# Attention in sixteen heads: ScalarE's exp one step, the transposes nine and the products with v ten steps behind the scores

## The chip, the cores and the metric

The kernel runs on one core of a Trainium2 chip. Time is device microseconds (us) of one execution, the median of several. The core has TensorE (PE in the profile; its weight loads are PEld), VectorE (DVE), ScalarE (ACT), GpSimd (POOL) and SyncE (SP, which issues the DMAs). Each takes its instructions in the order in which they were written, and they wait for each other by semaphores: `need(engine, semaphore, value)` holds that engine's queue at that place until the semaphore has the value.

## The reference

A layer norm, one attention block and a second layer norm, added to the input; 16 sequences of 512 rows of 512 numbers, 16 heads of 64, one key and value head shared by all, one extra "null" key and value taken from `cond_64`.

```python
xn = ln(x, g_norm)
q = (xn @ Wq).reshape(b, n, 16, 64).transpose(0, 2, 1, 3)
k, v = (xn @ Wkv)[..., :64], (xn @ Wkv)[..., 64:]
k, v = concat(null key, k), concat(null value, v)
sim = einsum('bhid,bjd->bhij', l2norm(q) * q_scale, l2norm(k) * k_scale) * 8 + bias
sim = where(causal or masked, -max, sim)
out = einsum('bhij,bjd->bhid', softmax(sim), v)
return x + ln(out.reshape(b, n, 1024) @ Wout, g_out)
```

The bias comes from a small network over the distance of two positions; it is made once, at the start.

## The kernel before, in words

A tile is 128 rows of x. There are 64 tiles, four to a sequence (j = 0 to 3), and tile j attends to (j+1) blocks of 128 keys, so its scores are n = 128(j+1) wide: 128, 256, 384, 512. The main part is `run`: for each tile, 16 steps h = 0 to 15, and each engine's code is a function `step(b, j, h)`, called in the same order on all. Nothing else orders the work: what a `step` writes first is first in that engine's queue.

At step h of a tile:

- TensorE transposes the probabilities of the head that is `LAG_T` steps back (line 403, results in two banks, even and odd heads). Then comes a `piece` of other work: for the next tile the transposes of x (step 1, line 338), keys and values (step 3, after the transposed null weights, line 346), q (steps 5, 6, 8, 9: line 325 to 327 with `wq_h`), the transposed keys (step 11, line 367) and the transposed q (steps 13, 15, 2, 4: line 378); for the tile before the product with Wout (steps 9 to 14, lines 325 to 327 with `wo_h`). Where the head `LAG_V` steps back is the 8th or the 16th of its tile, the product with v of those eight heads follows (line 418, (j+1) blocks: the PV burst). It needs all eight transposed heads copied. Last come the scores of head h (lines 436 and 437), in one of three banks.
- ScalarE copies even transposed heads (line 490; head 0 and head 8 wait until the burst before has read the buffer), high halves of x (495), keys and values (506), q (515) and its squares (517), and of the PV result (oT_h, line 529, at the burst's step), then does exp of a head (line 549).
- VectorE does low halves (`lo_half`, line 222): xT_l at step 2, q_l one step behind each transpose of q, oT_l one step behind the burst. It copies odd transposed heads (line 662), sums the squares (666, 670), makes q_norm (702, shared with GpSimd's 815), does the statistics and first part of the output (o_st to y, lines 722 to 729, at step 15), then adds bias and takes the smallest of head h (line 737). Behind each fourth head it does null_d (744), and den and rden (751, 753), the reciprocal of the softmax sum.
- GpSimd waits for rden, makes null_p (802) and scales the four heads of probabilities (line 806, two instructions), which the transposes wait for.

Two waits of `piece` matter below. The transposed keys at step 11 go into bank m0, which holds the squares of q's second half; so they wait for `norm2_done[1]`, VectorE's sum at step 10 (line 666). And q's first product at step 5 goes into bank m1, so it waits for `null_pT_ready`, the last thing VectorE does at step 4 before that step's score instruction.

## Time and profile before

| | us |
|---|---|
| median of 3 runs | 2221.42 |
| lowest and highest | 2220.19 to 2223.04 |
| the profiled execution's own time | 2222.24 |
| its span, first to last instruction | 2220.4 |
| mean granted TensorE clock | 0.987 |
| busy: PE, DVE, ACT, POOL | 2006.1 (90%), 1794.7 (81%), 1321.0 (59%), 1219.8 (55%) |
| scores of the first head begin, scores of the last | 124.6, 2193.4 |

Some 120 us at the start load and prepare weights and bias; the rest is the 64 tiles, 33 us each on average. A row of the timeline gives the start, the duration, the engine and line, what is written from what, and in brackets how long the engine stood idle before and who released it. A row of the waits gives the engine and what waited, whom for, the total, how often, and the longest.

### The profile page before, as it was taken

How to read it: one execution, taken by the hardware profiler on the slowest of the kernel's cores; microseconds unless marked ns; L12 is line 12 of the kernel's file. 1: busy time of each engine (PE TensorE's matmuls, PEld its weight loads, DVE VectorE, ACT ScalarE, POOL GpSimd, SP SyncE). 2: the span in 40 equal slices, each digit the busy share in tenths (PEclk: the TensorE clock that was granted, in tenths of full speed). 3: DMA queues.
4: the chain of work that ended last, by engine and by line, in shares of the span. 5: the costliest groups of instructions: out<-in, count | busy, mean ns of one | idle time of the engine just before them, and what ended most of it. 6: DMA issues, size and time to landing. Idle time of an engine off the chain costs nothing.

```text
span 2220.4 us, 39653 instructions
## 1 busy us (share of the span) xinstructions
PE 2006.1 (90%) x11320; PEld 1500.5 (68%) x11320; DVE 1794.7 (81%) x5271; ACT 1321.0 (59%) x3973; POOL 1219.8 (55%) x1552
## 2 busy tenths in 40 slices
PE   4589999999999999999999999999999999999997
PEld 1267676776777677677767777677766767676775
DVE  6468788888878888887888888788888888888885
ACT  2156566666656666665666656566666656666564
POOL 0055555565565556565565556556555655655563
PEclk9789999999999999999999999999999999999999
DMA  4200000000000000000000000000000000000000
GB/s 135 92 1 21 11 21 21 11 21 20 16 16 20 13 19 21 20 10 21 20 12 20 21 20 11 21 20 12 20 21 12 19 21 20 12 20 21 11 16 15
DMA packets 28405, 48.60 MB, mean 22 GB/s; under 512 B 4368, under 2 KB 6928, under 8 KB 28192
## 3 DMA queue, kind: packets, MB, share of 16 engines
q1 hardware_dynamic: 28192, 46.07, 6.8%
q8 instruction: 96, 1.57, 0.3%
q14 instruction: 117, 0.96, 0.1%
HBM read 29.24 MB, written 16.82 MB: 21 GB/s over the span
## 4 chain that ended last, share of the span: by engine, by line
PE 74%; DVE 15%; issue 8%; DMA 1%; ACT 1%; SPq 1%; DVEq 0%; POOL 0%; ACTq 0%
PE bank L418 13%; PE bank L325 12%; PE bank L327 12%; PE bank L326 12%; PE bank L403 9%; PE bank L436 6%; PE bank L437 5%; DVE probs L737 4%; PE bank L378 2%; DVE probs L662 2%; DVE q_l L222 2%; DVE xT_l L222 2%; DVE q_norm L702 1%; DVE null_pT L222 1%; PE bank L315 1%
## 5 line engine op out<-in xcount | busy, mean ns | idle before, releaser
L549 ACT ACTIVATE probs<-probs,neg_max 128x512 f32<-128x512 f32 (+3 forms) x1024 | 575.6, 562 | 617.7 <-DVE neg_max L737 613.8
L737 DVE CUSTOM_DVE_ANT_0 probs<-bank,bias,neg_null_s 128x512 f32<-128x512 f32 (+3 forms) x1024 | 559.1, 546 | 289.2 <-PE bank L437 240.7
L806 POOL TENSOR_TENSOR probs<-probs,rden 128x1024 f32<-128x1024 f32 (+3 forms) x512 | 642.2, 1275 | 0.0
L403 PE MATMUL bank<-ident,probs 128*128 128x128 f32 x2560 | 454.9, 276 | 21.5 <-DVE probs L662 7.7
L802 POOL TENSOR_TENSOR null_p<-null_e,rden 128x12 f32<-128x12 f32 x256 | 53.5, 209 | 686.7 <-DVE rden L753 686.6
L403 PEld LDWEIGHTS bank<-ident,probs 128*128 128x128 f32 x2560 | 318.4, 141 | 82.1 <-issue 28.5
L418 PE MATMUL bank<-probs,v 128*64 128x512 f32 x1280 | 303.7, 603 | 22.0 <-issue 22.0
L490 ACT ACTIVATE probs<-bank 128x512 f32<-128x512 f32 (+3 forms) x512 | 215.0, 420 | 146.5 <-PE bank L418 144.8
L436 PE MATMUL bank<-k_hl,q_hh 128*128 128x256 f32 (+2 forms) x768 | 292.5, 381 | 0.0
L325 PE MATMUL bank<-wq_h,xT_h 128*128 128x512 f32 x512 | 224.9, 439 | 50.1 <-DVE null_pT L222 49.7
L437 PE MATMUL bank<-k_hm,q_l 128*128 128x256 f32 (+2 forms) x768 | 260.7, 339 | 0.0
L795 POOL TENSOR_TENSOR rnorm<-norm2c,neg_half 128x8 f32<-128x8 f32 x128 | 215.7, 1685 | 81.2 <-DVE norm2c L670 81.2
L662 DVE COPY probs<-bank 128x512 f32<-128x512 f32 (+3 forms) x512 | 245.0, 479 | 3.4 <-PE bank L403 1.6
L325 PE MATMUL bank<-wo_h,oT_h 128*128 128x512 f32 x512 | 228.6, 446 | 0.0
L436 PEld LDWEIGHTS bank<-k_hl,q_hh 128*128 128x128 f32 x768 | 145.7, 190 | 95.0 <-issue 78.6
L326 PE MATMUL bank<-wq_l,xT_h 128*128 128x512 f32 x512 | 203.8, 398 | 0.0
L327 PE MATMUL bank<-wq_h,xT_l 128*128 128x512 f32 x512 | 203.5, 397 | 0.0
L327 PE MATMUL bank<-wo_h,oT_l 128*128 128x512 f32 x512 | 201.3, 393 | 0.0
L326 PE MATMUL bank<-wo_l,oT_h 128*128 128x512 f32 x512 | 201.0, 393 | 0.0
L418 PEld LDWEIGHTS bank<-probs,v 128*64 128x64 f32 x1280 | 85.2, 136 | 163.6 <-issue 163.4
L549 ACT ACTIVATION_READ_ACCUMULATOR probs<-probs,neg_max 128x1 f32 x1024 | 191.7, 187 | 0.0
L702 DVE TENSOR_TENSOR q_norm<-q_raw,rnorm 128x256 f32<-128x256 f32 x256 | 188.5, 737 | 0.0
(135 smaller groups left out, 3843.3 us busy)
## 6 DMA issues: line engine op xcount, KB each, us to landing
x_in<-in_x SPq DMA_DIRECT2D x64, 256.0 KB, 2.9
out<-y SPq DMA_DIRECT2D x64, 256.0 KB, 3.2
probs<-bias_table SPq DMA_DIRECT2D x4, 1024.0 KB, 10.1
probs<-in_L_cond_Wq SPq DMA_DIRECT2D x1, 2048.0 KB, 13.6
probs<-in_L_cond_Wout SPq DMA_DIRECT2D x1, 2048.0 KB, 14.9
bias<-in_L_cond_w SPq DMA_DIRECT2D x1, 1024.0 KB, 9.6
mask_u<-in_mask_BxS_bf SPq DMA_DIRECT2D x16, 64.0 KB, 3.0
bias<-in_L_cond_b SPq DMA_DIRECT2D x2, 256.0 KB, 6.6
```

The lines of the kernel that those rows point to most:

```text
L325: nc.tensor.matmul(dst, a_h, b_h, start=first, stop=False)
L326: nc.tensor.matmul(dst, a_h, b_l, start=False, stop=False)
L327: return nc.tensor.matmul(dst, a_l, b_h, start=False, stop=last)
L403: last = nc.tensor.transpose(pT_bank[hh % 2][:, k * P:(k + 1) * P], probs[:, s % TR, k * P:(k + 1) * P], ident[:])
L418: last = nc.tensor.matmul(o_bank[i * DH:(i + 1) * DH, :], v[:, k, :], probs[:, TR + i:TR + PR:2, k * P:(k + 1) * P], start=(k == 0), stop= ...
L436: nc.tensor.matmul(bank[:, 0:n], q_hh[:, h, :], hl, start=True, stop=False)
L437: nc.tensor.matmul(bank[:, 0:n], q_l1[:, h, :], hm, start=False, stop=True).then_inc(scores_made, 1)
L549: nc.scalar.activation(probs[:, (T * H + e) % TR, 0:n], probs[:, (T * H + e) % TR, 0:n], ACT.Exp, bias=neg_max[:, ej % 2, e:e + 1], scale= ...
L662: nc.vector.tensor_copy(probs[:, TR + hh % PR, 0:n], pT_bank[1][:, 0:n]).then_inc(pT_odd, 1)
L737: nc.vector.tensor_tensor_reduce(out=probs[:, (T * H + h) % TR, 0:n], in0=score_bank[(j * H + h) % SR][:, 0:n], in1=bias[:, h, S - n:S], s ...
L795: nc.gpsimd.tensor_tensor(rnorm[:, uj % 2, part], norm2c[:, uj % 2, part], neg_half[:, 0:8], ALU.pow).then_inc(rnorm_done, 1)
L806: nc.gpsimd.tensor_tensor(probs[:, at:at + 2, 0:n], probs[:, at:at + 2, 0:n], rden[:, qj % 2, lo:lo + 2].unsqueeze(2).to_broadcast([P, 2, ...
```

## The change

Three numbers of lag are one larger, and what hangs on the exp follows it. ScalarE's exp goes from lag 0 to lag 1 (its own step to the next), the transposes from 8 to 9, the products with v from 9 to 10. VectorE's den and rden and GpSimd's scaling for heads 4i to 4i+3 go from the step behind the fourth head to the one behind that. oT_h and oT_l follow the burst, as their places are given by `LAG_V`. Nothing is added or removed, and the steps of `piece` (x, keys, q, output) stay where they are.

```diff
-    LAG_T, LAG_V = 8, 9
+    LAG_E, LAG_T, LAG_V = 1, 9, 10
@@ ScalarE
-                eb, ej, e, there = head_at(b, j, h, 0)
+                eb, ej, e, there = head_at(b, j, h, LAG_E)
@@ VectorE (den, rden) and GpSimd (null_p, scaling)
-                qb, qj, qh, there = head_at(b, j, h, 1)
-                if there and h % QUAD == 0:
+                qb, qj, qh, there = head_at(b, j, h, LAG_E + 1)
+                if there and qh % QUAD == QUAD - 1:
```

VectorE where a tile of 512 keys gives way to one of 128 (steps 15 to 2), in the kernel before. L662 is the copy of an odd transposed head, the first one head 7:

```order
L662 COPY probs<-bank 128x512
L722 BN_STATS o_st<-bank 128x6
L729 SCALAR_TENSOR_TENSOR y<-bank,o_mv,g_out_b 128x512
L737 ISA probs,neg_max<-bank,bias,neg_null_s 128x512
L744 TENSOR_TENSOR null_d<-neg_max,neg_null_s 128x4
L222 TENSOR_TENSOR q_l<-bank,q_hh 64x512
L737 ISA probs,neg_max<-bank,bias,neg_null_s 128x128
L751 TENSOR_TENSOR den<-sums,null_e 128x4
L753 RECIPROCAL rden<-den 128x4
L222 TENSOR_TENSOR oT_l<-bank,oT_h 128x512
L662 COPY probs<-bank 128x512
```

The same place in the changed kernel:

```order
L722 BN_STATS o_st<-bank 128x6
L729 SCALAR_TENSOR_TENSOR y<-bank,o_mv,g_out_b 128x512
L737 ISA probs,neg_max<-bank,bias,neg_null_s 128x512
L744 TENSOR_TENSOR null_d<-neg_max,neg_null_s 128x4
L222 TENSOR_TENSOR q_l<-bank,q_hh 64x512
L662 COPY probs<-bank 128x512
L737 ISA probs,neg_max<-bank,bias,neg_null_s 128x128
L737 ISA probs,neg_max<-bank,bias,neg_null_s 128x128
L751 TENSOR_TENSOR den<-sums,null_e 128x4
L753 RECIPROCAL rden<-den 128x4
L222 TENSOR_TENSOR xT_l<-bank,xT_h 128x512
L222 TENSOR_TENSOR oT_l<-bank,oT_h 128x512
```

The copy of head 7, which the burst waits for, moved from ahead of the output's statistics to behind q_l. Two score instructions now stand ahead of den.

ScalarE around the second burst of the same tile (its steps 8 and 9), in the kernel before. L490 is the copy of head 0, which waits for the burst's end:

```order
L490 ACTIVATE probs<-bank 128x512
L529 ACTIVATE oT_h<-bank 128x512
L549 ACTIVATE probs,sums<-probs,neg_max 128x512
L515 ACTIVATE q_raw<-bank 128x512
L517 ACTIVATE bank<-bank 128x512
L549 ACTIVATE probs,sums<-probs,neg_max 128x512
```

And in the changed kernel (step 9):

```order
L490 ACTIVATE probs<-bank 128x512
L515 ACTIVATE q_raw<-bank 128x512
L517 ACTIVATE bank<-bank 128x512
L529 ACTIVATE oT_h<-bank 128x512
L549 ACTIVATE probs,sums<-probs,neg_max 128x512 x2
```

The burst and the second half of q now fall into one step, so q_raw and the squares stand between the copy that waits for the burst and oT_h.

## Rows read from the trace of the kernel before

**Rows 1.** Section 1 of the page: busy time, share of the span, instructions.
```profile
PE 2006.1 (90%) x11320; PEld 1500.5 (68%) x11320; DVE 1794.7 (81%) x5271; ACT 1321.0 (59%) x3973; POOL 1219.8 (55%) x1552
```

**Rows 2.** The waits: engine, what, whom for, us in total, times, longest.
```profile
PE bank L325 <- DVE null_pT L222: 49.7, 62, 1.2
PE bank L346 <- DVE xT_l L222: 37.8, 62, 0.8
PE bank L367 <- DVE norm L666: 3.7, 2, 2.1
ACT probs L490 <- PE bank L418: 144.8, 80, 3.6
```

**Rows 3.** Timeline of VectorE, from a 512-key tile to a 128-key tile.
```profile
1024.06 0.69 DVE L662 COPY probs<-bank 128x512 f32<-128x512 f32 x1
1024.66 0.69 DVE L722 BATCH_NORM_STATS2 o_st<-bank 128x6 f32<-128x512 f32 x1
...
1027.20 0.68 DVE L222 TENSOR_TENSOR q_l<-bank,q_hh 64x512 fp32r<-64x512 f32 x1
1029.21 0.35 DVE L737 CUSTOM_DVE_ANT_0 probs<-bank,bias,neg_null_s 128x128 f32<-128x128 f32 x1 [1.33 <-issue]
...
1032.00 2.12 DVE L702 TENSOR_TENSOR q_norm<-q_raw,rnorm 128x256 f32<-128x256 f32 x1
```

**Rows 4.** Timeline of TensorE, the same stretch.
```profile
1025.05 3.65 PE L418 MATMUL bank<-probs,v 128*64 128x512 f32 x16
1028.63 0.33 PE L436 MATMUL bank<-k_first,q_hh 128*128 128x128 f32 x1
...
1037.19 0.47 PE L325 MATMUL bank<-wq_h,xT_h 128*128 128x512 f32 x1 [0.78 <-DVE null_pT L222]
```

**Rows 5.** Timeline of GpSimd, the same stretch.
```profile
1030.10 3.75 POOL L806 TENSOR_TENSOR probs<-probs,rden 128x1024 f32<-128x1024 f32 x2
```

**Rows 6.** Timeline of VectorE, from a 128-key tile to a 256-key tile.
```profile
1057.43 0.28 DVE L662 COPY probs<-bank 128x128 f32<-128x128 f32 x1
1057.63 0.68 DVE L722 BATCH_NORM_STATS2 o_st<-bank 128x6 f32<-128x512 f32 x1
...
1059.76 0.68 DVE L222 TENSOR_TENSOR q_l<-bank,q_hh 64x512 fp32r<-64x512 f32 x1
```

**Rows 7.** Timeline of TensorE, the stretch of rows 6.
```profile
1057.81 1.08 PE L418 MATMUL bank<-probs,v 128*64 128x512 f32 x4 [0.18 <-issue]
1058.82 0.39 PE L436 MATMUL bank<-k_hl,q_hh 128*128 128x256 f32 x1
...
1066.78 0.47 PE L325 MATMUL bank<-wq_h,xT_h 128*128 128x512 f32 x1 [0.97 <-DVE null_pT L222]
```

**Rows 8.** Timeline of ScalarE behind the second burst of a 512-key tile.
```profile
1010.33 0.60 ACT L490 ACTIVATE probs<-bank 128x512 f32<-128x512 f32 x1 [2.45 <-PE bank L418]
1010.83 0.59 ACT L529 ACTIVATE oT_h<-bank 128x512 fp32r<-128x512 f32 x1
...
1012.44 0.58 ACT L515 ACTIVATE q_raw<-bank 128x512 f32<-128x512 f32 x1
1013.05 0.58 ACT L517 ACTIVATE bank<-bank 128x512 f32<-128x512 f32 x1
```

**Rows 9.** Timeline of TensorE, the stretch of rows 8.
```profile
1012.57 0.40 PE L436 MATMUL bank<-k_hl,q_hh 128*128 128x512 f32 x1
...
1015.76 0.27 PE L367 MATMUL bank<-ident,k_norm 128*128 128x128 f32 x1
```

**Rows 10.** Timeline of VectorE, the stretch of rows 8.
```profile
1013.92 0.69 DVE L666 TENSOR_REDUCE norm<-bank 128x8 f32<-128x512 f32 x1
1014.64 1.35 DVE L670 TENSOR_SCALAR norm2c<-norm 128x8 f32<-128x8 f32 x1
```

**Rows 11.** Windows: length, busy us and count by engine, granted clock, DMA share, GB/s.
```profile
800.00:803.40 3.40, 2.22 (x19) 1.88 (x18) 3.40 (x11) 2.75 (x9) 2.30 (x5) 1.00 0.01 2
803.40:806.90 3.50, 3.35 (x14) 2.82 (x14) 2.81 (x11) 2.71 (x11) 0.23 (x2) 0.51 0.18 11
```

More of the change, by code:

```diff
@@ L795, in step @@
                         nc.gpsimd.tensor_tensor(rnorm[:, uj % 2, part], norm2c[:, uj % 2, part], neg_half[:, 0:8], ALU.pow).then_inc(rnorm_done, 1)
-                qb, qj, qh, there = head_at(b, j, h, 1)
-                if there and h % QUAD == 0:
+                qb, qj, qh, there = head_at(b, j, h, LAG_E + 1)
+                if there and qh % QUAD == QUAD - 1:
                     T, n = tile_of(qb, qj), (qj + 1) * P
```

## The prediction

> **What bounds the kernel now.** I read the busy times first, then the waits, then the timeline of two places where one tile gives way to the next, engine by engine. TensorE is busy 2006.1 of 2220.4 us [rows 1], so most steps last as long as their matmuls. The waits say where TensorE is not the limit: almost all that it waits for in the 64 tiles is xT_l at step 3 (37.8 us, 62 times) and null_pT before q at step 5 (49.7 us, 62 times), both VectorE's. In the second half of a tile it hardly waits: 3.7 us for the squares before the transposed keys [rows 2]. So VectorE sets the pace in one stretch, from a PV burst at a tile's start to q's first product at step 5, and TensorE in the rest.
>
> In that stretch the reader is to see three things. The burst starts at 1025.05, just behind the copy of head 7 (1024.06, 0.69), and lasts until the next scores at 1028.63 [rows 3, 4]. While it runs, VectorE does the output's statistics, a score, null_d and q_l, and is idle only for the last 1.33 us before the score at 1029.21 [rows 3]. Then q_norm takes 2.12 us: it ends at 1034.12, just after GpSimd's scaling, at 1030.10 + 3.75 = 1033.85 [rows 3, 5]. From the burst's end to q's first product are 1037.19 - 1028.63 = 8.56 us [rows 4].
>
> By the Trainium skill, page "SBUF — State Buffer", section "SBUF: two separate sides", VectorE and GpSimd share one pair of ports as an exclusive lock that a VectorE instruction with two SBUF inputs needs for its whole length. The trace agrees with it in the 2.12 us above.
>
> **The change part by part.** Nothing is added, so each term is a wait that comes, goes or moves.
>
> *Exp one step later.* ScalarE no longer stands before each exp for VectorE. It is busy 59% [rows 1], and of the large waits of TensorE none is for it [rows 2]. Bounds: 0, and a gain of the rows-2 waits if they hung on it; they name VectorE. I take 0.
>
> *The first burst.* It moves from step 0 to step 1, and the copy of head 7 from step 15 to step 0, behind o_st to q_l. In the heavy case (512 to 128 keys) all from 1024.66 to the end of q_l moves ahead of the copy, and only the copy's own 0.60 leaves that place. It then starts at 1027.20 + 0.60 - 0.60 = 1027.20 and ends at 1027.89. The burst can start near 1028.0 instead of 1025.05: 2.95 us later [rows 3, 4]. The work that the burst used to hide now stands before it. Of it TensorE fills about 1.1 us with what now precedes the burst and stood right behind it (a score pair, a transposed head and x's transposes; an estimate); the rest is idle.
>
> What the burst hides instead is only one score instruction (0.35). Behind it the score, den, rden and GpSimd's scaling follow as before, at the same distance, and q_norm still ends with the scaling. So the 8.56 us stay, and q starts 2.95 us later. The wait for xT_l nearly vanishes, since xT_l has moved ahead of oT_l, but the same time is then lost before q. In the light case (128 to 256 keys) the copy goes from 1057.43 to 1059.76 + 0.60 - 0.20 = 1060.16, ends 1060.4, and the burst starts at 1060.5 instead of 1057.81: 2.7 later [rows 6, 7]. Here the scaling is short and doesn't hold VectorE, and q_l ran behind the burst's end (1059.76 against 1058.82). So q_l (0.6), one score (0.45) and 0.2 of gaps leave the stretch (an estimate), and 7.96 (1066.78 - 1058.82) becomes 6.7. Sum 1.45. The two boundaries between these have 256 and 384 keys scaled, and I put them by the heavy row: 2.9 each. Four boundaries: 2.95 + 1.45 + 2.9 + 2.9 = 10.2 us. Bounds: none below 0 for a delay of the copy; from above the full 3 us at each, 12.
>
> *The second burst.* It moves from step 8 to 9. Its transposed head 15 is copied long before, so it waits for nothing. But ScalarE's copy of head 0 waits for its end [rows 2, 8], and q_raw, the squares and oT_h queue behind it: 0.18 + 0.50 + 0.61 + 0.5 + 0.59 = 2.4 us after the burst [rows 8]. VectorE's step 10 begins with oT_l (0.6), then the copy of head 1 (0.6 to 0.69, as head 7's in [rows 3]) and the sum of squares (0.69) [rows 10]: 2.4 + 0.05 + 0.6 + 0.7 + 0.7 = 4.45 us after it. TensorE reaches the transposed keys earlier, since a score, a piece of q and a piece of output now come before the burst: 1015.76 - 1012.57 = 3.2, with the slower first score 3.3 us [rows 9]. It waits 1.2 us. Before, the sum was done at 1013.92 + 0.69 = 1014.61, 1.15 us early [rows 9, 10]. With 128 keys ScalarE and VectorE need 3.75 and TensorE 2.15: 1.6. Between: 1.35 and 1.4 (estimates from the same rows). With 512 keys norm2c is held by the scaling as before (1.35 us [rows 10]), now behind a later sum, and the chain to the transposed q is late by about 0.5 more. Sum over four tiles: 1.6 + 1.35 + 1.4 + 1.2 + 0.5 = 6.0. Bounds: 3, if the scores' backlog hides half, and 9, if GpSimd's lock holds each tile's q_norm.
>
> *VectorE's lateness at step 14.* den and rden (0.3) now stand between scores 13 and 14, the copy of an odd head (0.2 to 0.6) too, and the scaling they start holds q_norm of step 14 (by up to 0.9 with 512 keys, the rest of one of its two halves, 3.75 / 2 [rows 5]). VectorE ends score 14 later against TensorE by 0.3, 0.55, 0.45 and 1.8 us. All of it delays the first burst: 3.1. Bounds 0 and 4.
>
> *Clock.* The granted clock of this trace falls at few places. From 803.40 to 806.90 it is 0.51, the 1.2 GHz level, after 3.4 us in which TensorE was busy 2.22 [rows 11]. The changed kernel has three idle places of 1.2 to 2.5 us in each tile where it had two of about 0.7. Estimate from rows 11: a half-rate stretch can cost at most half of its 3.5 us, 1.7; in part it falls in waits. I take 0.65 per tile, bounds 0 and 1.7. By the Trainium skill, page "TensorE: Matmul & The Clock Gate", section "Part 1: The HAM clock gate", the clock halves after a stretch of little activity and returns with work; that speaks against this change.
>
> Sum: 10.2 + 6.0 + 3.1 = 19.3 us per four tiles. There are 63 boundaries, 63 / 4 x 19.3 = 304. With the clock, 63 x 0.65 = 41: 345 us. Against the profiled execution's own 2222.24 (span 2220.4, 1.8 around it) that is 2567; the median of the runs is 0.8 lower. I say 2565.
>
> **The rivals.**
> (a) Faster. The burst at step 1 runs while ScalarE and VectorE make x's halves, so the waits of rows 2 go: 49.7 + 37.8 = 87.5 saved, and ScalarE, freed of waits for the minimum, serves everyone sooner. 2222 - 88 = 2134. It needs xT_h to be copied during the burst; but the copy of head 8 stands first in ScalarE's step 1 and waits for the burst's end (144.8 us of such waits, 80 times [rows 2]). It also needs head 7's copy not to be late. It decides if VectorE reaches step 0's copy less than 0.5 us after TensorE is ready.
> (b) Slower, but only by the first burst: the sum of squares is in time, and VectorE's lateness at step 14 is caught up. 63 / 4 x 10.2 = 161, 2222 + 161 = 2383. For it: TensorE now waits almost nowhere in steps 6 to 15. Against: the 4.45 against 3.3.
> (c) Slower still: each of the three idle places starts a half-rate stretch in most tiles, and the bursts run at 1.2 GHz. 304 + 63 x 2.5 = 462, so 2684.
> (d) No difference: VectorE's idle time before the score (1.33 at [rows 3]) takes up the move. It is smaller than the 2.95.
>
> **How the numbers follow.** Forecast 0.58; (a) 0.05; (b) 0.20; (c) 0.14; (d) 0.03. The forecast's own range: 12 + 9 + 4 with 63 x 1 on one side gives 2222 + 394 + 63 = 2679, and 8 + 3 + 1 without clock gives 2222 + 189 = 2411. With (b) on one side in part and (c) on the other, 2390 to 2680. A measurement of this kernel can tell 0.2%, some 4 us. Faster 0.05, same 0.02, slower 0.93.
>
> **What would show it.** A wait of TensorE's L418 for VectorE's L662 (or idle time before the burst) of about 1 to 2 us at each tile, 60 times. L367 waiting for norm L666 some 60 times, 1 to 1.6 us. L346's wait for xT_l near 0, and q's wait for null_pT larger than 49.7 in total. ScalarE's order behind the second burst as shown, with oT_h ending 2.4 us after it. The time from a heavy burst's end to q again about 8.5 us. A mean granted clock below 0.987. Wrong would be: L367 without waits (then b), the time to q much under 8 (then VectorE had slack that I don't see), or a busy VectorE without idle time during the first burst.

## The result and the profile after

The changed kernel takes 2511.6 us (median of four runs, 2507.2 to 2514.6), the kernel before in the same session 2221.1 (2220.2 to 2223.0). The ratio is 1.1305, with a 95% interval of 1.1285 to 1.1324: slower by 290 us. The forecast was 2565, with 2390 to 2680 as its range. The sign and most of the size were right. Inside it one term was mis-sized, two waits were missing, and the clock fell in other places than said; they stand below. An execution more than 1.5% above the fastest of its kernel is left out of the medians and ratios here; this was so once, in experiment 2 (2473.7 us, granted clock 0.951).

The page of the changed kernel, its busy times and the shares of the chain that ended last, against [rows 1]:

```profile
span 2509.0 us, 39653 instructions
PE 2077.6 (83%) x11320; PEld 1517.5 (60%) x11320; DVE 1769.3 (71%) x5271; ACT 1311.0 (52%) x3973; POOL 1214.0 (48%) x1552
...
PE 54%; DVE 27%; issue 12%; ACT 4%; POOL 1%; DMA 1%; SPq 1%; DVEq 0%; ACTq 0%; POOLq 0%
```

The counts are those of before. TensorE has 71 us more busy time for the same matmuls. A lower clock can stand behind most of it: the mean granted clock is 0.966, before 0.987, and TensorE is busy for 116 us within half-rate stretches, before for 13. Half of the difference, 51 us, is an estimate of what the lower rate added. The rest of the 289 us of span is time in which TensorE is idle. In the chain TensorE gave up ground to VectorE: before it read PE 74%, DVE 15%, issue 8%.

The waits (engine, line, whom for; us in total, times, longest), against [rows 2]:

```profile
ACT probs L490 <- PE bank L418: 481.1, 127, 7.3
...
PEld bank L418 <- issue: 213.0, 512, 3.4
...
PE bank L367 <- DVE norm L666: 82.4, 64, 2.1
...
PE bank L338 <- DVE y L729: 65.6, 46, 1.5
...
PE bank L436 <- DVE neg_max L737: 45.8, 15, 3.1
...
PE bank L378 <- POOL q_norm L815: 38.7, 31, 2.3
...
PE bank L325 <- DVE null_pT L222: 34.1, 61, 0.9
```

L367 now waits in every tile, where before it waited twice [rows 2]. Two waits are new that the forecast did not have: x's transposes (L338) wait for VectorE's y at line 729, which reads the bank that they write, and a score (L436) waits for the minimum of an earlier one. The waits that the forecast knew have both shrunk: q's for null_pT to 34.1 and L346's for xT_l to 23.9 (not in the rows above).

A heavy boundary (512 keys to 128) of the changed kernel, TensorE first (start, duration, engine, line, what, and in brackets its idle time before and the releaser), against [rows 4]:

```profile
254.80 0.45 PE L436 MATMUL bank<-k_first,q_hh 128*128 128x128 f32 x1 [3.05 <-DVE neg_max L737]
...
256.13 1.06 PE L338 MATMUL bank<-ident,x_norm 128*128 128x128 f32 x4
...
257.12 5.60 PE L418 MATMUL bank<-probs,v 128*64 128x512 f32 x16
262.65 0.33 PE L436 MATMUL bank<-k_first,q_hh 128*128 128x128 f32 x1
...
268.63 0.63 PE L378 MATMUL bank<-ident,q_norm 128*128 128x128 f32 x4 [1.57 <-POOL q_norm L815]
...
270.14 0.47 PE L325 MATMUL bank<-wq_h,xT_h 128*128 128x512 f32 x1 [0.25 <-DVE null_pT L222]
```

VectorE in the same stretch, against [rows 3]:

```profile
250.31 1.33 DVE L702 TENSOR_TENSOR q_norm<-q_raw,rnorm 128x256 f32<-128x256 f32 x1
...
253.91 0.74 DVE L737 CUSTOM_DVE_ANT_0 probs<-bank,bias,neg_null_s 128x512 f32<-128x512 f32 x1
...
254.77 0.68 DVE L222 TENSOR_TENSOR q_l<-bank,q_hh 64x512 fp32r<-64x512 f32 x1
255.37 0.67 DVE L662 COPY probs<-bank 128x512 f32<-128x512 f32 x1
...
263.13 0.35 DVE L737 CUSTOM_DVE_ANT_0 probs<-bank,bias,neg_null_s 128x128 f32<-128x128 f32 x1 [6.82 <-PE bank L437]
...
265.76 0.45 DVE L702 TENSOR_TENSOR q_norm<-q_raw,rnorm 128x256 f32<-128x256 f32 x1
...
267.37 0.60 DVE L744 TENSOR_TENSOR null_d<-neg_max,neg_null_s 128x4 f32<-128x4 f32 x1
267.90 1.18 DVE L761 SCALAR_TENSOR_TENSOR y<-y,o_rs,x_in 128x512 f32<-128x512 f32 x1
```

And GpSimd there, against [rows 5]:

```profile
264.03 1.89 POOL L806 TENSOR_TENSOR probs<-probs,rden 128x1024 f32<-128x1024 f32 x1
265.88 2.08 POOL L806 TENSOR_TENSOR probs<-probs,rden 128x1024 f32<-128x1024 f32 x1
```

Rows 5 show the same two instructions as one row of 3.75 us. The second of them, in the kernel before:

```profile
1031.95 1.89 POOL L806 TENSOR_TENSOR probs<-probs,rden 128x1024 f32<-128x1024 f32 x1
```

Five things are to be seen. The copy of head 7 ends at 256.04 and the burst starts at 257.12. TensorE stood still for 3.05 us ahead of score 0, before the burst and not at it. The burst took 5.60 us where it took 3.65 before [rows 4]. VectorE was idle 6.82 us during it, where before it had 1.33 [rows 3]. And from the burst's end to q are 270.14 - 262.65 = 7.49 us, not 8.56: q_norm took 0.45 us and not 2.12.

At a light boundary (128 keys to 256) the copy of head 7 is what the burst waits for last. TensorE, then VectorE:

```profile
1188.79 0.63 PE L338 MATMUL bank<-ident,x_norm 128*128 128x128 f32 x4 [1.41 <-DVE y L729]
1190.00 1.08 PE L418 MATMUL bank<-probs,v 128*64 128x512 f32 x4 [0.58 <-issue]
```

```profile
1189.62 0.27 DVE L662 COPY probs<-bank 128x128 f32<-128x128 f32 x1
```

The copy ends at 1189.89 and the burst starts at 1190.00. Ahead of that, x's transposes had waited 1.41 us for y.

The same over all tiles, as means of tiles 5 to 60, worked out from the records of the two traces. Each stretch goes from the start of one instruction to the start of the next that is named, and a burst ends where the next score starts. All are us; the four columns are the boundaries into a tile with 128 keys (the heavy one), 256, 384 and 512:

| stretch | before | after | difference, sum of four |
|---|---|---|---|
| score 14 to the first burst | 2.34 / 1.37 / 1.90 / 2.75 | 7.78 / 4.40 / 5.10 / 5.95 | +14.87 |
| the burst | 3.58 / 1.01 / 1.87 / 2.73 | 4.89 / 1.01 / 2.59 / 2.73 | +2.03 |
| its end to q's first product | 8.56 / 8.04 / 7.89 / 9.11 | 7.48 / 5.97 / 7.46 / 7.54 | -5.16 |
| score 5 to score 14 | | | +6.55 |

Sum 18.29 per four tiles; 63 / 4 x 18.29 = 288 us, which is the difference of the two spans, 288.6. The stretch that is left, from q's first product to score 5, differs by 0.05.

The second burst of a 128-key tile in the changed kernel, TensorE, ScalarE and VectorE in turn. It answers to [rows 8 to 10], which show a 512-key tile:

```profile
282.42 0.33 PE L436 MATMUL bank<-k_first,q_hh 128*128 128x128 f32 x1
...
286.15 0.30 PE L367 MATMUL bank<-ident,k_norm 128*128 128x128 f32 x1 [1.47 <-DVE norm L666]
```

```profile
282.60 0.28 ACT L490 ACTIVATE probs<-bank 128x128 f32<-128x128 f32 x1 [5.65 <-PE bank L418]
282.77 0.59 ACT L515 ACTIVATE q_raw<-bank 128x512 f32<-128x512 f32 x1
283.40 0.58 ACT L517 ACTIVATE bank<-bank 128x512 f32<-128x512 f32 x1
283.89 0.59 ACT L529 ACTIVATE oT_h<-bank 128x512 fp32r<-128x512 f32 x1
```

```profile
284.51 0.69 DVE L222 TENSOR_TENSOR oT_l<-bank,oT_h 128x512 fp32r<-128x512 f32 x1 [0.97 <-ACT oT_h L529]
...
285.32 0.68 DVE L666 TENSOR_REDUCE norm<-bank 128x8 f32<-128x512 f32 x1
```

This is the forecast's chain: 286.15 - 282.42 = 3.73 us from the burst's end to the transposed keys, where it said 3.75. TensorE waits 1.47 us of it (forecast 1.6). With 512 keys the chain takes 4.45 us in the mean, as it said.

The clock, in windows of the changed kernel (from:to, length, busy us and count of PE, PEld, DVE, ACT, POOL, granted clock, DMA share, GB/s), against [rows 11]:

```profile
250.00:253.40 3.40, 1.75 (x14) 1.38 (x12) 3.33 (x8) 1.90 (x4) 3.40 (x3) 1.00 0.00 0
...
253.80:260.60 6.80, 5.80 (x20) 3.03 (x22) 2.48 (x8) 0.91 (x3) 0.68 (x2) 0.53 0.00 0
```

TensorE is busy 1.75 of 3.40 us, and then the clock is 0.53, near the 1.2 GHz level, for 6.8 us in which the heavy burst runs. From 160 us on, the changed kernel spends 130 us at half rate in 28 stretches, the kernel before 16 us in 5.

### The profile page after: what moved, and what is told of

It reads as the page before. It is cut to its first block, busy times and chain, and to the rows that moved or that the text cites. A ratio compares the mean times of both kernels' runs of the same rounds, so it can differ in the third digit from the quotient of the medians.

```text
span 2509.0 us, 39653 instructions
## 1 busy us (share of the span) xinstructions
PE 2077.6 (83%) x11320; PEld 1517.5 (60%) x11320; DVE 1769.3 (71%) x5271; ACT 1311.0 (52%) x3973; POOL 1214.0 (48%) x1552
## 3 DMA queue, kind: packets, MB, share of 16 engines
q8 instruction: 96, 1.57, 0.3%
## 4 chain that ended last, share of the span: by engine, by line
PE 54%; DVE 27%; issue 12%; ACT 4%; POOL 1%; DMA 1%; SPq 1%; DVEq 0%; ACTq 0%; POOLq 0%
PE bank L418 13%; PE bank L325 8%; PE bank L327 7%; PE bank L326 7%; DVE probs L737 6%; PE bank L403 5%; DVE probs L662 5%; DVE q_norm L702 4%; PE bank L436 4%; PE bank L437 3%; PE bank L378 2%; DVE y L729 2%; PE bank L338 2%; DVE q_l L222 2%; DVE o_st L722 2%
## 5 line engine op out<-in xcount | busy, mean ns | idle before, releaser
L806 POOL TENSOR_TENSOR probs<-probs,rden 128x1024 f32<-128x1024 f32 (+3 forms) x512 | 650.9, 1292 | 0.0
L490 ACT ACTIVATE probs<-bank 128x512 f32<-128x512 f32 (+3 forms) x512 | 222.6, 435 | 556.6 <-PE bank L418 481.1
L403 PE MATMUL bank<-ident,probs 128*128 128x128 f32 x2560 | 459.6, 278 | 2.6 <-DVE probs L662 2.0
L418 PE MATMUL bank<-probs,v 128*64 128x512 f32 x1280 | 339.5, 663 | 44.3 <-issue 44.2
L403 PEld LDWEIGHTS bank<-ident,probs 128*128 128x128 f32 x2560 | 325.2, 142 | 49.2 <-issue 3.9
L436 PE MATMUL bank<-k_hl,q_hh 128*128 128x256 f32 (+2 forms) x768 | 292.9, 382 | 0.0
L325 PE MATMUL bank<-wq_h,xT_h 128*128 128x512 f32 x512 | 224.7, 439 | 34.6 <-DVE null_pT L222 34.1
L662 DVE COPY probs<-bank 128x512 f32<-128x512 f32 (+3 forms) x512 | 246.0, 481 | 2.2 <-PE bank L403 1.5
L795 POOL TENSOR_TENSOR rnorm<-norm2c,neg_half 128x8 f32<-128x8 f32 x128 | 216.2, 1689 | 30.1 <-DVE norm2c L670 28.5
L418 PEld LDWEIGHTS bank<-probs,v 128*64 128x64 f32 x1280 | 93.0, 150 | 213.0 <-issue 213.0
L378 PE MATMUL bank<-ident,q_norm 128*128 128x128 f32 x1024 | 159.1, 279 | 67.9 <-POOL q_norm L815 38.7
L436 PEld LDWEIGHTS bank<-k_hl,q_hh 128*128 128x128 f32 x768 | 146.1, 190 | 100.0 <-issue 71.0
L549 ACT ACTIVATION_READ_ACCUMULATOR probs<-probs,neg_max 128x1 f32 x1024 | 197.7, 193 | 0.0
```

The lines of the kernel that those rows point to most:

```text
L325: nc.tensor.matmul(dst, a_h, b_h, start=first, stop=False)
L403: last = nc.tensor.transpose(pT_bank[hh % 2][:, k * P:(k + 1) * P], probs[:, s % TR, k * P:(k + 1) * P], ident[:])
L418: last = nc.tensor.matmul(o_bank[i * DH:(i + 1) * DH, :], v[:, k, :], probs[:, TR + i:TR + PR:2, k * P:(k + 1) * P], start=(k == 0), stop= ...
L436: nc.tensor.matmul(bank[:, 0:n], q_hh[:, h, :], hl, start=True, stop=False)
L490: nc.scalar.activation(probs[:, TR + hh % PR, 0:n], pT_bank[0][:, 0:n], ACT.Copy).then_inc(pT_even, 1)
L549: nc.scalar.activation(probs[:, (T * H + e) % TR, 0:n], probs[:, (T * H + e) % TR, 0:n], ACT.Exp, bias=neg_max[:, ej % 2, e:e + 1], scale= ...
```

## The experiments

All were timed in three rounds beside the kernel before. Lines are those of each kernel.

**1. Only the exp and its followers later** (`LAG_T`, `LAG_V` back at 8 and 9). It asks what the new lag of exp, den, rden and scaling costs without the others.

```diff
-    LAG_E, LAG_T, LAG_V = 1, 9, 10
+    LAG_E, LAG_T, LAG_V = 1, 8, 9
```

> Only the exp (with den, rden and the scaling) is one step later; transposes stay 8 and products with v 9 steps behind. Theory (the loss comes from the burst's new place, not from the exp): near the kernel before, 2222 to 2255 us. GpSimd's scaling starts one step later, so at a tile's start q_norm and the output's last instruction meet it a little more, 0 to 0.5 us a tile. TensorE's L367 waits for nothing; its first burst starts where it did. Rival (the later exp and the later scaling are the loss): 2400 or more. Second rival (ScalarE no longer waiting for the minimum helps): under 2215.

2321.0 us, ratio 1.0444 (1.0428 to 1.0459). Slower by 99 us, a miss: 2222 to 2255 was expected. Three waits for GpSimd stand in its trace; before, the second is 13.5 us and the others are not among the larger ones:

```profile
PEld bank L346 <- POOL null_p L802: 64.8, 63, 1.2
...
PEld bank L403 <- POOL probs L806: 47.5, 83, 2.3
PE bank L378 <- POOL q_norm L815: 44.2, 46, 1.9
```

The transposes stand where they were, and the scaling of their heads a step later, so the scaled probabilities are late for them. Whether the exp's lag costs anything by itself, this run can't say; experiment 5 does.

**2. Only the transposes and products later** (exp at lag 0, den as before).

```diff
-    LAG_E, LAG_T, LAG_V = 1, 9, 10
+    LAG_E, LAG_T, LAG_V = 0, 9, 10
```

> Transposes 9 and products with v 10 steps behind, exp at lag 0 and den, rden, scaling as in the kernel before. Theory: most of the loss is here; slower than before by 200 to 290 us, 2420 to 2510. rden then comes ahead of the first burst and GpSimd scales while it runs, so q_norm at step 2 meets no lock; that may give up to 1 us a tile against the changed kernel. L367 waits 1.2 to 1.6 us a tile as there. Rival (exp lag is the loss): near 2222.

2458.9 us (median of three runs, 2436.6 to 2469.1), ratio 1.1046 (1.0979 to 1.1114), as expected. Some 237 of the 290 us come with the place of the transposes and the two bursts alone; the runs lie 32 us apart, so this is known to some 15 us. L367's wait is all there: 82.5 us, 64 times. The rest, some 53 us, comes with the later exp, den, rden and scaling on top.

**3. oT_h ahead of q_raw and the squares** on ScalarE, in the changed kernel. It should free VectorE earlier behind the second burst.

```diff
+                (the block of oT_h, line 529, moved up here, unchanged)
                 for half, bank in ((0, m1), (1, m0)):
                     if up and h == Q_DONE[half]:
```

> The changed kernel, with ScalarE's oT_h written ahead of q_raw and the squares of the same step. Theory: oT_h ends 1.1 us after the second burst instead of 2.3, VectorE's sum of squares then hangs on the squares alone and ends near 2.8 (128 keys) to 3.35 us (512 keys) after the burst instead of 3.75 to 4.45. L367's wait falls from 1.3 us a tile to 0.7 with 128 keys and 0 with 512: gain 0.9 to 1.2 a tile, 55 to 75 us, so 2437 to 2457. Rival (VectorE's own backlog sets the sum, not ScalarE's queue): within 10 us of 2511.

2511.4 us, ratio 1.130 (1.1283 to 1.1317): no change against the changed kernel, a miss. The number is the rival's, but not for its reason, as the wait did go, from 82.4 to 30.4 us:

```profile
PE bank L367 <- DVE norm L666: 30.4, 64, 2.1
```

But the time didn't follow. Its bursts are slower than the changed kernel's (line 418, busy us in total, mean ns; the last number is the idle time ahead and its releaser):

```profile
L418 PE MATMUL bank<-probs,v 128*64 128x512 f32 x1280 | 379.1, 730 | 44.4 <-issue 44.2
```

In the changed kernel this row reads 339.5 us and 663 ns, before 303.7 and 603. The mean granted clock is 0.945, and TensorE is 233 us at half rate. The first bursts take 5.06 / 1.49 / 3.32 / 4.38 us at the four boundaries. Per four tiles, score 5 to score 14 is 2.72 us shorter than in the changed kernel, 43 us in all, and the first bursts are 3.03 us longer, 48 us in all. So the shorter wait was paid back in the bursts; whether the clock is the cause, experiment 6 tests.

**4. Score banks counted over all tiles.** The bank of a score is (j x 16 + h) mod 3, with j restarting in each sequence, so the last score of one sequence and the first of the next share bank 0. The edit uses the tile's running number T, on TensorE and VectorE and in the wait for the bank.

```diff
-                    bank = score_bank[(j * H + h) % SR]
+                    bank = score_bank[(T * H + h) % SR]
```

> The changed kernel, with the score bank counted over all tiles instead of within a sequence, so the first score of a sequence no longer takes the bank of the last score of the one before. Theory: at the 15 heavy boundaries the first score, which stands 3.3 us for VectorE's score 15, starts at once. What is behind it then waits for the output's y (bank m1) and the copy of head 7, which are late for the same reason; so only 1 to 1.5 us each come back, and TensorE's clock may stay up there (up to 1.3 more): 2470 to 2497. The other three boundaries are unchanged. Rival (the wait for the bank is the whole delay there): 15 x 3.3 = 50 us, 2461 or less.

2502.0 us, ratio 1.1265 (1.1241 to 1.1288): 10 us less than the changed kernel, where 15 to 42 were expected, and the two intervals touch. The wait of L436 is gone, the heavy boundary has score 14 to the burst in 6.80 us instead of 7.78, and its burst takes 3.83 instead of 4.89. But x's transposes now wait there too (one row of the waits):

```profile
PE bank L338 <- DVE y L728: 91.8, 61, 1.8
```

and two of the other three bursts are slower (1.24 / 2.41 / 3.17 us, where the changed kernel has 1.01 / 2.59 / 2.73). TensorE met VectorE at the next wait. The new wait at the sequence's end is real and was not foreseen, but most of its 45.8 us was lost anyway.

**5. Den, rden and scaling later, exp at lag 0**, in the kernel before. The rest is untouched.

```diff
-                qb, qj, qh, there = head_at(b, j, h, 1)
-                if there and h % QUAD == 0:
+                qb, qj, qh, there = head_at(b, j, h, 2)
+                if there and qh % QUAD == QUAD - 1:
```

> The kernel before, exp at lag 0, but den, rden and GpSimd's null_p and scaling one step later (behind the step after). It parts what was changed together in e1. Theory A (what made e1 slower by 4.4% is the later scaling: null_p is late for step 3, the scaling meets q_norm and y, and at step 13 den stands ahead of scores): 2300 to 2325, with TensorE's waits for null_p and for the scaling (L346 and L403 on GpSimd, 65 and 48 us in e1) there as well. Theory B (the exp behind ScalarE's copies is late for something): 2222 to 2240.

2328.5 us, ratio 1.0469 (1.0453 to 1.0485), 3.5 us above the 2300 to 2325 expected, with the waits as expected. The whole loss of experiment 1 is the later den and scaling. The exp's own lag is worth 2321.0 - 2328.5 = -7.5 us there, by the ratios -5.5, and the two intervals touch: nothing, or a small gain. The waits are those of experiment 1:

```profile
PEld bank L346 <- POOL null_p L802: 64.4, 63, 1.2
...
PEld bank L403 <- POOL probs L806: 45.8, 83, 1.7
PE bank L378 <- POOL q_norm L815: 45.8, 47, 1.9
```

**6. Experiment 3 with filler matmuls.** TensorE does transposes of the identity into the idle PV bank, 10 at step 1 and 24 at step 0 of a sequence's first tile. Nothing uses their results.

```diff
+                if real(b, j, -1) and (h == 1 or (h == 0 and j == 0)):
+                    need(pe, oTl_ready, 2 * (tile_of(b, j) - 1))
+                    for k in range(10 if h else 24):
+                        nc.tensor.transpose(o_bank[:, 0:P], ident[:], ident[:])
```

> e3 (oT_h first), with unused transposes of the identity into the idle PV bank: 10 at step 1 ahead of x's transposes, 24 at step 0 of a sequence's first tile ahead of its score. They stand where TensorE waits for the output's y or for score 15, and cost at most 0.3 us a tile where the wait is shorter. Theory (e3's gain of 52 us at L367 was eaten by the granted clock, half rate for 233 us instead of 130): the clock goes back to 0.97 or more, half-rate stretches below 120 us, the PV bursts take 3.6, 1.0, 1.9, 2.7 us again; 2420 to 2470. Rival (the waits moved, the clock is a symptom): 2500 to 2530.

2444.6 us, ratio 1.0992 (1.0975 to 1.1008), as expected. Work was added and 67 us were won:

```profile
L422 PE MATMUL bank<-probs,v 128*64 128x512 f32 x1280 | 302.9, 601 | 41.2 <-issue 41.1
```

The bursts are back at 601 ns a matmul, the mean clock at 0.985, and TensorE is 28.5 us at half rate instead of 233. The waits ahead of the bursts did not move: score 14 to the first burst takes 23.2 us per four tiles, in experiment 3 23.1. The bursts did, from 14.25 to 9.19 us per four tiles, which is their length in the kernel before. So the lower clock cost experiment 3 about 67 us, and it had eaten what the shorter wait of L367 gave. By the Trainium skill, page "TensorE: Matmul & The Clock Gate", section "Part 1: The HAM clock gate", the default state is throttled and activity releases the throttle. The trace agrees: these matmuls do no work that anything needs, and the mean clock is 0.985 where it was 0.945.

**7. Copy of head 7 back to its old place**, at the end of step 15, in the changed kernel. By the forecast this copy released the first burst; if it alone did, moving it back would win 2.7 to 2.95 us at each boundary.

```diff
-                if there and hh % 2:
+                if there and hh % 2 and hh != 7:
...
+                bb, jj, hh, there = head_at(b, j, h, LAG_T - 1)
+                if there and hh == 7:
+                    (the same copy, ahead of o_st)
```

> The changed kernel, with VectorE's copy of head 7 put back to step 15 ahead of o_st. The prediction named this copy as what lets the first burst start. If it alone did, the burst would start 2.7 to 2.95 us earlier at each boundary: some 160 us, near 2350. The trace of the changed kernel shows x's transposes waiting for y (bank m1, 65.6 us) ahead of the burst and the first score of a sequence waiting for score 15 (45.8 us), both VectorE's of the same stretch. By these only the 0.5 to 1.0 us behind x's transposes go, and y comes 0.3 to 0.6 later: 2495 to 2520.

2521.1 us, ratio 1.1336 (1.1319 to 1.1353), 1 us above the expected 2495 to 2520 and 10 us slower than the changed kernel, though the two intervals overlap. Its heavy boundary, TensorE and then its waits:

```profile
257.13 0.44 PE L436 MATMUL bank<-k_first,q_hh 128*128 128x128 f32 x1 [3.65 <-DVE neg_max L744]
258.46 1.06 PE L338 MATMUL bank<-ident,x_norm 128*128 128x128 f32 x4
259.45 5.13 PE L418 MATMUL bank<-probs,v 128*64 128x512 f32 x16
```

```profile
PE bank L338 <- DVE y L736: 83.6, 46, 1.9
...
PE bank L436 <- DVE neg_max L744: 54.7, 15, 3.7
```

Everything on VectorE behind the copy is later by the copy, and TensorE waits for that: at score 0 in the heavy boundary, at x's transposes in the others. The idle time directly before the burst is gone (in the changed kernel 0.58 / 0.85 / 1.11 us at the boundaries into 256, 384 and 512 keys), but score 14 to the burst is 8.30 / 4.56 / 4.51 / 5.23 us, against 7.78 / 4.40 / 5.10 / 5.95: two boundaries win 0.6 to 0.7, two lose. So the copy is the last of the waits at three boundaries, and with it gone the one before it holds nearly as long.

The 10 us themselves are not this. The mean clock is 0.950, half-rate time 204 us where the changed kernel has 130, and the first bursts are 1.86 us longer per four tiles, 29 us in all. What the copy's place costs or gives without the clock is some 10 us of gain (0.63 us per four tiles ahead of the burst; an estimate).

**8. Den and rden ahead of the score** at steps 0 and 8, in the kernel before. If q_norm asks late in the scaling, an earlier scaling should bring it out earlier.

```diff
+                if h in (0, 8):
+                    (den and rden of the last four heads)
                 if real(b, j):
                     (score h)
...
+                if h not in (0, 8):
                     (den and rden, as before)
```

> The kernel before, with den and rden of steps 0 and 8 ahead of the score instruction instead of behind it: they then run while the PV burst does, in VectorE's idle time (1.3 us at a heavy first burst, 3.0 at the second). GpSimd scales 1 to 1.5 us earlier there, and q_norm at step 2 (2.12 us, 1.7 of it waiting for the scaling) ends earlier. e2 had this order and took 6.6, 5.85, 6.5, 7.25 us from the burst's end to q against 7.5, 6.0, 7.5, 7.5 in the changed kernel. Theory: 0.7 to 1.3 us a tile back, 2140 to 2178. Rival (q_norm then hits the scaling's other half, or null_p is not what counts): 2215 to 2225.

2197.7 us, ratio 0.9888 (0.9871 to 0.9904). A gain, but 20 us short of the range. Burst's end to q falls in the heavy tile (8.56 to 7.26) and the 512-key one (9.11 to 8.37); in the two light ones it grows by 0.15 (8.20, 8.03). Transposes wait for the scaling a little oftener: L403 for POOL 25.6 us, before 13.5.

**9. The scaling in four instructions** of one head each, in place of two of two heads, in the kernel before.

```diff
-                    for lo in (qh - 3, qh - 1):
-                        ... probs[:, at:at + 2, 0:n] ...
+                    for lo in range(qh - 3, qh + 1):
+                        ... probs[:, at:at + 1, 0:n] ...
```

> The kernel before, with GpSimd's scaling in four instructions of one head instead of two of two. It tests why the time from a first burst's end to q fell in the changed kernel (heavy boundary 8.56 to 7.48 us) where the prediction left it: there q_norm asks during the first half and gets in between the halves; before it asked 0.03 us after the second had begun and waited 1.7 us for its end. Theory: with four parts q_norm waits 0.9 us at most at the heavy boundary and the stretch falls from 8.56 to 7.6 to 8.0; the scaling itself gets longer by GpSimd's fixed time a piece (0.1 to 0.3 us for each). 0.5 to 1 us at the wide boundaries, nothing or a small loss at the light one: 2195 to 2218. Rival (q_norm waits for something else than the instruction in flight): 2222 or more, stretch unchanged.

2180.0 us, ratio 0.9814 (0.9797 to 0.983): more than expected. In this kernel each transpose waits for the scaling of its own head and no longer of a pair. That is not where the gain lies, as these waits grew (L403 for POOL 31.1 us, before 13.5). At the heavy boundary VectorE and GpSimd read:

```profile
1014.82 0.42 DVE L702 TENSOR_TENSOR q_norm<-q_raw,rnorm 128x256 f32<-128x256 f32 x1
```

```profile
1012.92 4.22 POOL L806 TENSOR_TENSOR probs<-probs,rden 128x512 f32<-128x512 f32 x4
```

q_norm takes 0.42 us in the middle of the scaling and not 2.12 [rows 3], though it comes at the same place, 3.37 us behind the burst's end in both kernels. The scaling itself is longer, 739 us in all against 642. The burst's end to q falls from 8.56 to 7.40 at the heavy boundary, and q_norm's mean over its 256 instructions from 737 to 567 ns.

The gain has two parts. From the burst's end to q it is 1.76 us per four tiles, nearly all of it into 128 and into 512 keys; at the two light boundaries q_norm now takes longer (0.88 and 0.87 us, before 0.59 and 0.58) and q starts no more than 0.13 earlier. The other 1.08 us lie ahead of the first burst: the q_norm of step 14 falls from 0.77 / 1.00 / 1.55 to 0.51 / 0.65 / 1.05 us in tiles with 128, 256 and 384 keys, and score 14 to the burst behind it by 0.23 / 0.35 / 0.50.

**10. Output and statistics of x a step later** (`Y_AT` 19 to 20, `STATS_AT` 6 to 7), in the kernel before. The output's last instruction (line 761) then stands behind null_pT, which q waits for. The statistics move because the load of x that they read waits for that output. GpSimd's x_rs, which follows the statistics, is adapted to them.

```diff
-    FINISH_AT, Z_AT, Y_AT = 15, 15, 19
+    FINISH_AT, Z_AT, Y_AT = 15, 15, 20
...
-    STATS_AT, X_NORM_AT = 6, 8
+    STATS_AT, X_NORM_AT = 7, 8
```

> The kernel before, with the output's last instruction (L761, 0.75 us on VectorE) behind score 4 instead of score 3, and the statistics of the loaded x at step 7 instead of 6 (its load waits for it). It then stands behind null_pT, which q's first product waits for. Theory (VectorE's chain from the burst to null_pT sets q's start): 0.6 to 0.75 us a tile, 2175 to 2188, and the wait of L325 for null_pT near 0. Rival (null_pT then waits for ScalarE's null_pT_hi or for the transposes of keys instead): 2200 to 2222.

2188.0 us, ratio 0.9849 (0.9834 to 0.9864), as expected. The burst's end to q is shorter by 0.66 to 0.72 us at every boundary, and q's wait for null_pT drops from 49.7 [rows 2] to 7.7 us.

**11. Experiments 8 and 10 together**, in the kernel before.

> e12 (den and rden ahead of the scores of steps 0 and 8) and e13 (the output's last instruction later) together. If both shorten the same chain of VectorE's they add: e12 gave 25 us, e13 is expected at 35 to 47, so 2150 to 2165. If q's start then hangs on another engine they don't: 2175 or more.

2173.5 us, ratio 0.9787 (0.9773 to 0.9802). The gains add up in part: 48 us, where the two alone give 26 and 33; the range was 2150 to 2165, so it is a miss by 9. The stretch from the burst's end to q itself is 4.01 us shorter per four tiles, where the two alone make it 1.74 and 2.73 shorter; half-rate time is 39 us, where they have 22 and 12.

**12. Experiments 8, 9 and 10 together**, in the kernel before.

> e14 (den and rden ahead of the scores of steps 0 and 8, the output's last instruction behind score 4) with e6 (scaling in four instructions). e14 gave 48 us and e6 41. They share a part: both shorten q_norm's wait for the scaling at the first burst (8.56 us from the burst's end to q became 6.7 in e14 and 7.4 in e6), while e6 alone lets the first burst start up to 0.5 us earlier. Theory: 60 to 75 us in all, 2146 to 2162, the kernel faster than both. Rival (q's start then hangs on the keys, TensorE's own work, 6.5 us behind the burst): 2165 to 2175.

2160.3 us (2156.8 to 2166.9), ratio 0.9725 (0.9701 to 0.9749), as expected and the fastest of all: 63 us under the kernel before. Its page:

```profile
PE 2006.7 (93%) x11320; PEld 1510.9 (70%) x11320; DVE 1750.0 (81%) x5271; ACT 1312.6 (61%) x3973; POOL 1319.2 (61%) x2064
```

TensorE's busy time is that of before [rows 1], at 93% of the span. The burst's end to q is 6.76 / 7.55 / 7.36 / 7.67 us.

## Why the prediction was right, and where it was wrong

**That the bursts' later place costs most: right.** Experiment 2 has it alone: some 237 of 290 us.

**The first burst.** Its start was to move by 2.95 / 2.7 / 2.9 / 2.9 us, and VectorE's lateness at step 14 to add 0.3 / 0.55 / 0.45 / 1.8. Their sum is 14.5 per four tiles; the time from score 14 to the burst grew by 14.87. By boundary, with each lateness put ahead of the boundary that its tile leads into (1.8 is of a 512-key tile, so it stands before the heavy one), it is 4.75 / 3.0 / 3.45 / 3.35 against 5.44 / 3.03 / 3.20 / 3.20. Only the heavy boundary exceeds it, and there the new wait for a score bank lies. From score 11 to 14 the 512-key tiles alone lose something (0.67). The q_norm of their step 14 takes 1.33 us where it took 0.41, the 0.9 of the forecast; in the other three it is held less than before (0.62 / 0.74 / 1.04, before 0.77 / 1.00 / 1.55).

**What releases the burst: right at three boundaries, but with two waits missing.** In tiles 5 to 60 the burst starts 0.10 us behind the end of the copy of head 7 at the boundaries into 256, 384 and 512 keys, and 1.08 us behind it at the heavy one. But of the idle time ahead of the burst, 3.05 / 2.02 / 2.27 / 2.57 us, only 0 / 0.58 / 0.85 / 1.11 stand directly before it. The rest is at x's transposes, which the forecast had as work that fills the time and which themselves wait for y, and in the heavy boundary at score 0, which waits for its bank. Both are in VectorE's same queue, so the size came out. The remedy did not: by the forecast's step alone an earlier copy wins 2.7 us or more at each boundary, and experiment 7 won 0.7 at the best one and lost 0.5 at the heavy one. Without the wait for the bank (experiment 4) the burst of the heavy boundary, too, starts 0.10 us behind the copy.

**The stretch from the burst's end to q: wrong, the term that was mis-sized.** The prediction said that the 8.56 us stay, and took only 1.25 off, in the light case. Measured are -1.08 / -2.07 / -0.43 / -1.57, together -5.16 against -1.25. Of the forecast's excess this is (5.16 - 1.25) x 63 / 4 = 62 us; it missed by 53. The false premise is in the sentence that den and the scaling follow at the same distance and q_norm still ends with the scaling. One of the two score instructions between the burst's end and q_norm now runs ahead of it, so q_norm comes 3.10 us behind the burst's end and not 3.37. And the scaling is two instructions. Before, the second began at 1031.95, q_norm came at 1032.00, and it was held for 2.12 us [rows 3]. In the changed kernel q_norm comes at 265.76, while the first (264.03, 1.89) still runs, and is through in 0.45; the second, entered at 265.88, takes 2.08 and not 1.89. By these lengths q_norm went first and GpSimd waited for it. Experiment 9 shows it as cause: with q_norm at the same place and four instructions in place of two, it takes 0.42. Experiment 2 fits: there q_norm meets no scaling, takes 0.41 to 0.42 us at all four boundaries, and the stretch is 6.60 / 5.85 / 6.48 / 7.25.

By boundary q_norm goes from 2.13 / 0.59 / 0.58 / 1.19 us to 0.45 / 0.42 / 1.14 / 0.44. Into 384 keys it now falls into the second instruction and is held longer, and that is the boundary that wins least. Into 256 keys the -2.07 are mostly not the lock, as q_norm gives 0.17 of them; there the work that left the stretch, q_l and a score, is worth more than the 1.25 forecast. At the heavy boundary q_norm ends 1.94 us earlier, of which 0.87 are lost again, as null_d (0.60 us, before 0.16) and y (1.18, before 0.75) are held instead; and TensorE's L378 waits for GpSimd's q_norm in some tiles. By the Trainium skill, page "SBUF — State Buffer", section "SBUF: two separate sides", whichever starts first has the shared pair of ports for the whole instruction. The durations above agree. So the question for a VectorE operation with two SBUF inputs is in which instruction of GpSimd it arrives. The prediction named that rule and took it by halves at step 14, but behind the burst it treated the two halves as one.

**The second burst: right.** 5.87 us from score 5 to 11 against 6.0; by tile they are 1.99 / 1.50 / 1.31 / 1.08 against 1.6 / 1.35 / 1.4 / 1.7. L367 waits 64 times, 1.3 us in the mean, for the squares' sum, and the chain behind the burst ran as written. Experiment 3 takes 52 us of the wait away, and experiment 6 shows that they come back where the clock doesn't take them.

**VectorE's lateness: near in size.** 3.1 per four tiles are 49 us. The changed kernel takes 2511.6 - 2458.9 = 53 us more than experiment 2, whose runs lie 32 us apart, so the times alone say little. In the two traces 2.4 us per four tiles of the difference lie between score 11 and the burst, where the forecast had its 3.1. Another 2.3 lie behind the burst, as experiment 2 has the scaling out of q_norm's way.

**Exp one step later at nothing: right for the exp, but tested badly.** The exp alone is worth between nothing and -7.5 us (experiment 5 beside 1). The expectation of experiment 1 was wrong because it priced the den and the scaling at nothing as well: with the transposes in their old place they cost 105 us. In the changed kernel the transposes move with them, and their wait for the scaling doesn't arise (L403 for POOL 1.8 us); that of L346 for null_p does in part, at 31.0 us of experiment 1's 64.8.

**The clock.** 41 us were forecast. The first bursts alone are 2.03 longer per four tiles, 32 us, and half-rate time grew by 114 us. The places are not as said. The forecast had three idle places in each tile; of the 28 half-rate stretches, 15 start ahead of the burst of the 15 heavy boundaries and 8 ahead of a burst into 384 keys. None starts ahead of a burst into 256, and none at L367's wait. Why experiment 3, with less idle time, had 233 us at half rate is open; it moved the waits' places, but no run tells which place decides.

**What would show it.** Right: L367, the order on ScalarE, the mean clock under 0.987. In part: the idle time before the first burst, which is 0 to 1.1 us directly before it and 2.0 to 3.1 with the waits at score 0 and x's transposes. Wrong: L346's wait for xT_l near 0 (it was 23.9, with another 31.0 for null_p), q's wait for null_pT above 49.7 (34.1), and a heavy burst's end to q of about 8.5 us. That last one was 7.48, with 5.97 to 7.54 at the others, and the prediction itself had named a time much under 8 as a sign that VectorE had slack it did not see. A VectorE without idle time during the first burst, its other such sign, was not there: 6.82 us idle.

**The range.** Its low end, 2411, is worked out with 8, 3 and 1 us, where the terms' own bounds were 0, 3 and 0; with those it would lie lower.

**The rivals.** (a) faster: the waits of [rows 2] were to go, but only 30 of their 88 us did, and copies of heads still waited for the bursts (ACT L490, 481 us). (b) only the first burst: refuted by L367. (c) bursts at half rate in most tiles: true of experiment 3, in part of the changed kernel. (d) no difference: refuted.

## What to carry to other kernels

A product that covers another engine's work is worth more than its own time: ask what it hides at its old place and what it leaves bare at the new one. Look at which instruction of the neighbouring engine a VectorE instruction with two SBUF inputs falls into, and price it in halves, not as one block; splitting the neighbour can be worth it (-41 us in the kernel before, with 97 us more busy time on GpSimd). When a wait on TensorE goes and the time stays, read the granted clock before you drop the theory.

## What the runs showed of the hardware

The granted clock fell where TensorE had idle time of 1 to 3 us at a few places of each tile: from 160 us on, half-rate time is 16 us before, 130 in the changed kernel and 233 in experiment 3, and unused matmuls gave 67 us back. A VectorE instruction with two SBUF inputs was let in between two GpSimd instructions that follow each other without a pause, at 0.45 and 0.42 us, where one that came 0.05 us after the second began took 2.12. The GpSimd instruction behind it then read 2.08 us in place of 1.89.
